# Attention denominators: two key tiles added on VectorE before one product with ones

## The edit

For fills 4 to 7 of a round, `weigh` multiplies with the mask as well as with the bias. Once `values` has read fill 4 (or 6), VectorE adds the next fill's slot to it, and one product of the sum with ones (`sb["credit"]`, set to 1.0) takes the place of two `sums`; it stands in the next iteration of TensorE, before `values`. `p_made` counts two more per round, and `weighed(F)` gives the count after fill F. The gain g0's load is counted with w0 and b0.

```diff
+def weighed(F):
+    n, f = divmod(F, NF)
+    return F + 1 + 2 * n + (f > 6) + (f > 8)
...
-            sp.dma_start(rows["g0"][:], bcast(a["g0"], D)).then_inc(s_gain, 16)
+            sp.dma_start(rows["g0"][:], bcast(a["g0"], D)).then_inc(s_rows, 16)
...
+            pool.memset(sb["credit"][:, len(MOE_CREDITS) + 2:], 1.0)
...
             def values(F):
-                pe.wait_ge(e["p_made"], F + 1)
+                pe.wait_ge(e["p_made"], weighed(F))
...
+                if f in (4, 6):
+                    ins.then_inc(e["v_made"], 1)
...
+            def pair_sums(F):
+                pe.wait_ge(e["p_made"], weighed(F + 2) + 1)
+                for h in range(2):
+                    for x in range(2):
+                        rows = slice(DH * h + QD * x, DH * h + QD * (x + 1))
+                        ins = pe.matmul(psV[rows, 1, 0:256].rearrange("p (n q) -> p n q", q=DH), sb["credit"][:],
+                                        blocks(E[:, F % 4, h], x), start=False, stop=False, skip_group_check=True)
+                ins.then_inc(e["pv_made"], 2)
...
+                        f = (F - 2) % NF
                         if d or it:
+                            if f in (6, 8):
+                                pair_sums(F - 4)
                             values(F - 2)
-                            if F % NF == 4:
+                            if f == 2:
                                 sums(F - 2)
                         beside(table, it, "mid", steps)
                         if d or it:
                             values(F - 1)
-                            if F % NF != 4:
+                            if f in (0, 8):
                                 sums(F - 2)
-                            sums(F - 1)
+                            if f not in (4, 6):
+                                sums(F - 1)
                         beside(table, it, "end", steps)
+                pair_sums(8 * NF * (b + 1) - 4)
...
             def weigh(F):
...
-                    ins = dve.tensor_tensor(E[:, F % 4, :, at:at + w], E[:, F % 4, :, at:at + w],
-                                            EB[n % 2][:, :, q - P * j:q - P * j + w], ALU.mult)
+                    cells, bias = E[:, F % 4, :, at:at + w], EB[n % 2][:, :, q - P * j:q - P * j + w]
+                    if 4 <= f < 8:
+                        mask = sb["maskr"][:, n // 8 * NT + j:n // 8 * NT + j + 1]
+                        ins = dve.scalar_tensor_tensor(out=cells, in0=cells, scalar=mask, in1=bias, op0=ALU.mult, op1=ALU.mult)
+                    else:
+                        ins = dve.tensor_tensor(cells, cells, bias, ALU.mult)
...
+            def add_pair(F):
+                n, f = divmod(F, NF)
+                dve.wait_ge(e["v_made"], 2 * n + (f == 6) + 1)
+                dve.wait_ge(e["p_made"], weighed(F + 2))
+                dve.tensor_tensor(E[:, F % 4], E[:, F % 4], E[:, (F + 1) % 4], ALU.add).then_inc(e["p_made"], 1)
...
                         weigh(F)
+                        if F % NF in (6, 8):
+                            add_pair(F - 2)
                         beside(table, it, "mid", steps)
                         weigh(F + 1)
```

More of the change, by code:

```diff
@@ L256, in beside @@
             steps[name](n)
-EVENTS = ("v_stage", "qn_stage", "ln_stage", "x_stage", "null_stage", "k_stage", "s_made", "exp_made", "p_made", "pv_made", "ev_made", "den_made", "r0_made", "rr_made", "rx_made", "nrm_made", "q_made", "sq_made", "qn_made", "tq_made", "qh_made", "ql_made",
+EVENTS = ("v_stage", "qn_stage", "ln_stage", "x_stage", "null_stage", "k_stage", "s_made", "exp_made", "p_made", "v_made", "pv_made", "ev_made", "den_made", "r0_made", "rr_made", "rx_made", "nrm_made", "q_made", "sq_made", "qn_made", "tq_made", "qh_made", "ql_made",
           "xn_made",
@@ L306, in attention @@
     pM = psQ[:, 0:NTT]
-    s_rows, s_gain, s_b1g1, s_cond, s_gn, s_W, s_mask, s_wg = (
-        sem("s_" + n) for n in ("rows", "gain", "b1g1", "cond", "gn", "W", "mask", "wg"))
+    s_rows, s_b1g1, s_cond, s_gn, s_W, s_mask, s_wg = (
+        sem("s_" + n) for n in ("rows", "b1g1", "cond", "gn", "W", "mask", "wg"))
     s_w1, s_w2, s_late, s_wo = sem("s_w1"), sem("s_w2"), sem("s_late"), sem("s_wo")
@@ L389, in eb_load @@
                 elif n > 1:
-                    sp.wait_ge(e["p_made"], NF * (n - 1))
+                    sp.wait_ge(e["p_made"], (NF + 2) * (n - 1))
                 if n % 8 == 1 and n > 1:
@@ L468, in xt_load @@
                     if t < 2:
-                        sp.wait_ge(e["p_made"], NF * 8 * (b + 1))
+                        sp.wait_ge(e["p_made"], (NF + 2) * 8 * (b + 1))
                     else:
@@ L885, in values @@
                             rows = slice(DH * h + QD * x, DH * h + QD * (x + 1))
-                            pe.matmul(psV[rows, 0, q - 512 * c:q - 512 * c + w], V3[:, j, QD * x:QD * (x + 1)],
-                                      E[:, F % 4, h, at:at + w], start=False, stop=(f + 1 in ENDS), skip_group_check=True)
+                            ins = pe.matmul(psV[rows, 0, q - 512 * c:q - 512 * c + w], V3[:, j, QD * x:QD * (x + 1)],
+                                            E[:, F % 4, h, at:at + w], start=False, stop=(f + 1 in ENDS), skip_group_check=True)
+                if f in (4, 6):
+                    ins.then_inc(e["v_made"], 1)
             def sums(F):
@@ L1151, in layer_gain @@
                 gain = rows["g1" if layer else "g0"]
-                dve.wait_ge(*((s_b1g1, 32) if layer else (s_gain, 16)))
+                dve.wait_ge(*((s_b1g1, 32) if layer else (s_rows, 48)))
                 for c in range(NT):
@@ L1455, in _ @@
             dve.tensor_copy(flipr[:], sb["flip"][:])
-            dve.wait_ge(s_rows, 32)
+            dve.wait_ge(s_rows, 48)
             for c in range(NT):
@@ L1668, in load_group @@
         else:
-            sp.wait_ge(self.at["p_made"], NF * (8 * B - 1))
+            sp.wait_ge(self.at["p_made"], (NF + 2) * (8 * B - 1))
         for u in range(2):
@@ L1805, in credits @@
         for name, n in MOE_CREDITS.items():
-            pool.memset(self.sb["credit"][:, n_:n_ + 1], 0.0).then_inc(self.c[name], n)
+            pool.memset(self.sb["credit"][:, n_:n_ + 1], 1.0).then_inc(self.c[name], n)
             n_ += 1
         for q in self.y_out:
-            pool.memset(self.sb["credit"][:, n_:n_ + 1], 0.0).then_inc(q, 16)
+            pool.memset(self.sb["credit"][:, n_:n_ + 1], 1.0).then_inc(q, 16)
             n_ += 1
```

## What the kernel has to compute

```python
sim = jnp.einsum('bhid,bjd->bhij', q, k) * SCALE + attn_bias   # q, k of unit length, times gains
sim = jnp.where(causal, neg, sim)
sim = jnp.where(m, sim, neg)                                    # m: the mask of the keys
attn = jax.nn.softmax(sim, axis=-1)                             # its denominator: the sum over keys
out = jnp.einsum('bhij,bjd->bhid', attn, v)
return ln(out @ Wout, g_out)
```

## The kernel as it stood

| what | value |
|---|---|
| time, median of 3 | 2095.28 us |
| profiled execution: own time, span | 2097.72 us, 2096.0 us |
| TensorE matmul, busy | 1953.7 us (93%) |
| TensorE weight load, busy | 1393.9 us (67%) |
| VectorE, busy | 1457.9 us (70%) |
| ScalarE, busy | 1160.4 us (55%) |
| values (L886), sums (L898): matmul busy | 291.5 us, 160.4 us |
| weigh (L1253): VectorE busy | 357.4 us |

### One profiled run, no edit

How to read it: one execution, slowest core, us unless ns; L and a number is a source line. 1 busy time by engine, 2 the same in 40 slices (tenths; PEclk the granted TensorE clock), 3 DMA queues, 4 the chain that set the end, 5 groups by cost and what they waited for, 6 DMA issues and landing times.

```text
span 2096.0 us, 40950 instructions
## 1 busy us (share of the span) xinstructions
PE 1953.7 (93%) x15182; PEld 1393.9 (67%) x15183; DVE 1457.9 (70%) x2794; ACT 1160.4 (55%) x2077; POOL 152.8 (7%) x221
## 2 busy tenths in 40 slices
PE   4679999999999999999999999899969999999997
PEld 2466666786665686666686665587756666666776
DVE  7747778766778766778766767675247777777566
ACT  3326877635777635777636778622126666666221
POOL 0000000000000000000000000005610000000563
PEclk9869999999999999999999999999989999999999
DMA  5133111134111135111035112158953333332786
GB/s 180 62 126 112 61 62 61 49 113 152 62 62 62 37 111 167 62 62 61 31 116 167 61 42 81 56 207 301 381 195 100 100 100 100 100 100 85 244 260 198
DMA packets 149615, 245.84 MB, mean 117 GB/s; under 512 B 19392, under 2 KB 69184, under 8 KB 147408
## 3 DMA queue, kind: packets, MB, share of 16 engines
q1 hardware_dynamic: 133808, 202.71, 29.3%
q0 software_dynamic: 10240, 33.56, 4.7%
q10 hardware_dynamic: 5408, 7.37, 1.0%
HBM read 155.45 MB, written 88.15 MB: 116 GB/s over the span
## 4 chain that ended last, share of the span: by engine, by line
PE 70%; DVE 11%; ACT 8%; issue 6%; DMA 4%; POOL 1%; SPq 0%; DVEq 0%; ACTq 0%; POOLq 0%
PE psS L2057 9%; PE psV L886 9%; PE psS L856 7%; PE psQ L921 6%; PE psS L1021 6%; PE psT L2080 6%; PE psS L2000 5%; PE psV L898 4%; ACT rs L601 2%; ACT E L579 2%; PE psV L1021 2%; PE psT L940 2%; PE psV L2043 1%; DMA xsc<-x_rows 1%; DVE E L1253 1%
## 5 line engine op out<-in xcount | busy, mean ns | idle before, releaser
L1253 DVE TENSOR_TENSOR E<-E,EB 128x1024 f32<-128x1024 f32 (+3 forms) x384 | 357.4, 955 | 133.5 <-ACT E L579 132.4
L579 ACT ACTIVATE E<-psS,negc 128x1024 f32<-128x1024 f32 (+1 forms) x320 | 326.7, 1023 | 104.9 <-PE psS L856 101.6
L886 PE MATMUL psV<-E,V 128*32 128x512 f32 (+3 forms) x3072 | 291.5, 497 | 1.9 <-DVE E L1253 1.8
L856 PE MATMUL psS<-QT,KT 64*128 64x512 f32 (+3 forms) x2304 | 260.0, 361 | 5.3 <-ACT E L579 5.3
L2229 DVE TENSOR_TENSOR wc<-wgu,wc 128x1024 fp32r<-128x1024 f32 x144 | 175.7, 1220 | 91.8 <-ACT wc L1933 91.8
L856 PEld LDWEIGHTS psS<-QT,KT 64*128 64x128 f32 x2304 | 186.6, 187 | 56.4 <-issue 20.5
L601 ACT ACTIVATE rs<-den 32x256 f32<-32x256 f32 x512 | 211.4, 413 | 6.2
L921 PE MATMUL psQ<-Wst,xnTh 128*128 128x256 f32 x896 | 178.5, 297 | 10.6 <-DVE qn L1289 8.3
L2057 PE MATMUL psS<-wc,xeTh 128*128 128x512 f32 x576 | 186.6, 405 | 0.0
L886 PEld LDWEIGHTS psV<-E,V 128*32 128x32 f32 x3072 | 79.5, 110 | 126.7 <-issue 103.2
L921 PEld LDWEIGHTS psQ<-Wst,xnTh 128*128 128x128 f32 x896 | 140.3, 193 | 34.9 <-issue 19.1
(11 more groups left out here) (328 smaller groups left out, 3694.6 us busy)
## 6 DMA issues: line engine op xcount, KB each, us to landing
EB<-bias_rows SPq DMA_DIRECT2D x32, 1024.0 KB, 6.2
sorted_rows<-zero SPq DMA_DIRECT2D x4, 4608.0 KB, 22.7
xe<-sorted_rows SPq DMA_DIRECT2D x72, 256.0 KB, 2.6
expert_rows<-yo SPq DMA_DIRECT2D x72, 256.0 KB, 2.0
Wst<-wq_parts SPq DMA_DIRECT2D x16, 1024.0 KB, 8.3
xtok<-in_x SPq DMA_DIRECT2D x8, 1024.0 KB, 10.0
xt<-in_x SPq DMA_DIRECT2D x32, 256.0 KB, 3.0
x_rows<-y SPq DMA_DIRECT2D x32, 256.0 KB, 2.0
```

What stands on the lines that cost most here:

```text
L579: act.activation(E[:, F % 4, :, 0:w], psS[F % 2][:, :, 0:w], ACT.Exp, bias=sb["negc"][:]).then_inc(e["exp_made"], 1)
L856: ins = pe.matmul(psS[F % 2][:, h, at:at + w], KT[rows, ks, j * P:(j + 1) * P], QT[rows, n % 2, qs, q:q + w], start=(s == 0), stop=(s == 2))
L886: pe.matmul(psV[rows, 0, q - 512 * c:q - 512 * c + w], V3[:, j, QD * x:QD * (x + 1)], E[:, F % 4, h, at:at + w], start=False, stop=(f + 1 ...
L1253: ins = dve.tensor_tensor(E[:, F % 4, :, at:at + w], E[:, F % 4, :, at:at + w], EB[n % 2][:, :, q - P * j:q - P * j + w], ALU.mult)
```

## A guess before measuring

The prediction took TensorE to bound the attention stage: -31 us of its work and +9 us from late slots gave -22 us net, so 2073 us, range 2062 to 2091.

## Measured

Change in run time: +3.8%.

| what | before | after |
|---|---|---|
| time, median | 2095.97 us (4 runs) | 2175.3 us (4 runs, 2174.34 to 2175.74) |
| ratio | | 1.0377, 95% interval 1.0365 to 1.039 |
| attention stage: length; TensorE busy in it | 1177 us; 1138.04 us | 1255 us; 1147.18 us |
| sum of length x (1 - granted clock) over 4 us stretches of the stage | 8.4 us | 42.7 us |

The account below looks back on a forecast made before the run.

Parts of the forecast that it names:

- -31 us for TensorE's work: Attention stage, key fills 4 to 7: four denominator passes become two, 0.97 us less in each of 32 rounds, about 31 us.
- 0 for the additions: VectorE's 78 us of additions lift it from 76% to about 83% in its fullest stretches, still below TensorE; no time charged.
- the late slots: E's slots, freed one iteration later, delay exponentials, weigh and scores: 0.5 us per two rounds plus next-batch windows, 9 us together.
- TensorE is the limit: Attention stage: TensorE busy 145.05 of 150 us, so removing its work shortens the stage unless a new wait replaces it.
- The mask costs nothing: VectorE's weigh: a 128x512 scalar_tensor_tensor takes 685 ns, the plain product 689 ns, so masking adds no time.
- The other side that the prediction named: Each of 64 later products stalls TensorE 0.6 us; 38 us outweigh the 31, giving 2102 us; slower was given 0.10.

## Looking back

### Why the prediction was wrong

The main cause of the 79 us is that the change puts two new delays on a loop that runs through all three engines (scores, exponential, weigh, products), and each of them makes TensorE wait for longer than the work taken from it. The 64 additions stand in VectorE's queue ahead of steps that TensorE needs: without them the time fell from 2175.3 to 2124.5 us. The pair's product stands behind transposes that wait for those steps, and holds two slots of E until then: issued ahead of the transposes it came to 2142.0 us. With the additions left out and the product moved ahead, the kernel took 2088.4 us, 6 us less than before (2094.7 us on the same chip). The forecast was -31 us for TensorE's work, 0 for the additions and +9 for the late slots; these runs give -6, +51 and, without the additions, +36.

- **TensorE is the limit; work taken from it shortens the stage.** True of the kernel before, whose TensorE was idle 39 of 1177 us. After the change it is idle 108 of 1255 us, 69 us more, for the most part in waits for VectorE and ScalarE. The limit had moved to the loop's latency.
- **The denominators' four passes become two, 31 us.** Locally right: the iterations in which two old sums fall away without a new product are 0.8 to 0.9 us shorter. With both delays removed only 6 us of it became time. In the last iteration of a window (two rounds) the transposes of the next queries then wait up to 0.7 us for VectorE's norm, a wait that the kernel before doesn't have.
- **VectorE goes from 76% to about 83% and stays below TensorE, so the additions cost nothing.** This step failed, and by the most: leaving the additions out took 51 us off. They took the busy time that was forecast (1225 ns each, 78.4 us in all), but the share was an average over 150 us. The place that lost most is the fifth iteration of the windows that prepare the next batch, 9.0 us before and 16.8 us after. Just ahead of it VectorE was busy 9.82 of 10.8 us (91%) already in the kernel before (length, then TensorE, its weight loads, VectorE, ScalarE, GpSimd busy; the clock is the third number from the end):

```profile
657.60:668.40 10.80, 10.53 (x107) 5.58 (x103) 9.82 (x15) 9.11 (x17) 0.00 (x0) 1.00 0.01 2
```

At the turns between two windows VectorE was not full, but had a chain of small steps on which TensorE waits. In the traces its instructions run one after the other in the order of the program, so an addition delays whatever is behind it, the null key's steps included. The same additions on idle data, for which nothing waits, cost 25 us when put into the kernel before, and 35.5 us in the kernel with the late product and without the real additions. For the size of one addition the Trainium skill, VectorE: DVE Perf Modes, section on the TRN2 errata, gives (N + 151) / 0.96 ns for an fp32 `tensor_tensor` add, 1224 ns for 1024 elements as an estimate; the trace agrees, with 1225 ns.
- **The mask costs nothing.** Nearly: with the mask as a scalar per partition the product takes 1281 ns for 1024 elements, the plain one 1222 ns, 7.6 us for 128 of them on VectorE. The row that the forecast rested on had a constant as its scalar. What this alone adds to the time was not tried.
- **Late slots give back 9 us.** The mechanism was named, and its size was off: moving the product ahead of the transposes is worth 33 us with the additions and 36 us without. The forecast priced the delay by the two score groups (1.91 us). It left out what stands between scores and product: transposes of the null key (a wait of 2.85 us) and of the next batch (2.52 us), which wait for VectorE, so that one exponential waited 5.33 us. The other side that the prediction named, 2102 us by this chain alone, was itself too low: with the late product and no additions the kernel took 2124.5 us.
- **Not in the prediction at all: the clock.** In one of the iterations that lost most TensorE stood idle for 2.52 and then for 1.53 us. Its granted clock was 1.00 (2.4 GHz) before, and 0.60, 0.93, 0.50 and 0.50 (1.2 GHz) in the four stretches of 4 us from the end of the first gap on, and 16 value products took 3.32 us instead of 1.92 us. After a gap of 2.85 us elsewhere the clock stayed at 1.00; what makes the difference is open. Summed over the stage as length x (1 - clock), this is 42.7 us after and 8.4 us before. The 34 us more are close to an estimate of what has to be explained, 38 us: busy time rose by 9 us in the stage although 29 us of matmuls (32 rounds x 0.9 us) were gone. With the additions left out and the product moved ahead the sum was back at 8.6 us, so the clock followed the waits. The Trainium skill, TensorE: Matmul & The Clock Gate, Part 1, has two clocks, 1.2 and 2.4 GHz, and says that "the default state is throttled, and activity releases the throttle." The trace agrees with the two levels, 0.50 and 1.00; but from 712 to 720 us TensorE was busy 8.00 of 8.00 us and its clock stayed at 0.50.

### What to carry to other kernels

When work moves from a full engine to one that looks idle, read the receiving engine's busy share in the few microseconds at the place where the work lands, and what stands behind it in its queue, not its mean over the stage. An instruction that frees a buffer belongs ahead of anything on its engine that can wait. A gap on TensorE costs more than its length when the clock falls behind it, so price a new wait with the slower matmuls that follow.

### What the runs showed of the hardware that was not expected

A `scalar_tensor_tensor` with a scalar per partition took 1281 ns at 128x1024 and one with a constant 685 ns at 128x512, where plain fp32 products took 1222 and 689 ns: here the form with a scalar per partition cost about 60 ns more an instruction, the one with a constant nothing. TensorE stayed at 0.50 of its clock in a stretch in which it was busy the whole time: from 712 to 720 us, 8.00 of 8.00 us. A gap of 2.52 us was followed by a fall of the clock, and one of 2.85 us was not.
